# Seven block products for the experts' first layer in a graph and mixture-of-experts kernel

## The edit

From the second group on (48 of the 56 units) the first layer is computed from 7 products of 128 by 128 by 448 instead of 8, in the Winograd form of Strassen's scheme. Both operands are cut in four: the weights by halves of input and output channels, the inputs by halves of channels and nodes. Sums of weight blocks (`S1`, `S2`, `S4`, and one made in place) are made once on VectorE, during the first group; sums of input blocks (`T1`, `T2`, `T4`, and one in place) four times 448 columns for each group, in `node(7)`. The 7 products are single matmuls, each into its own use of a bank. Their sums are made by VectorE in five additions (`join`), three of 448 columns and two of 896, into `h1` and two further slots, in SBUF; ScalarE first copies product 0 out of its bank and then applies batch norm and relu in place, from SBUF.

The third layer of unit u-1 is moved into unit u, in pieces of 2, 2 and 3 blocks between the products (`tiles` on TensorE, `adds` on VectorE); only the last unit's stands behind it. The first group keeps 8 matmuls, except that its unit 7 has its third layer moved into unit 8. `node` is regrouped: k=0 keeps only the small factors, the rows are in k=1 and 2, the normalised rows in k=3, the router sums in k=3 to 7, the transpose in k=5, the input sums in k=7. The bias rows stay on VectorE, in other places. ScalarE's roots and exponentials move to between its two rounds of relus. The three functions `in_seven` below are TensorE's, ScalarE's and VectorE's, in this order, with `node` of VectorE ahead of the last.

```diff
-        FIRST_BIAS = {1: (0,), 3: (1,), 4: (2,), 5: (3,), 6: (4, 5, 6, 7)}
-        LATER_BIAS = {1: (3,), 5: (4,), 6: (5, 6, 7)}
-        EARLY = 3
+        FIRST_BIAS = {1: (0,), 3: (1,), 4: (2,), 5: (3,), 6: (4, 5, 6, 7)}
+        LATER_BIAS = {0: (0, 1), 1: (2,), 2: (3,), 3: (4,), 5: (5,), 6: (6,), 7: (7,)}
...
+                def in_seven(e, q, t):
+                    u = unit(e, t)
+                    s = in_blocks(u)
+                    def block(bank, weights, nodes):
+                        pe.matmul(ps_h[bank][:, 0:HN], weights, nodes, start=True, stop=True).then_inc(S["block_products"], 1)
+                    if e == 0:
+                        pe.wait_ge(S["turned"], ONE + t(1))
+                        pe.wait_ge(S["weight_sums"], ONE + 4)
+                        pe.wait_ge(S["input_sums"], ONE + t(4))
+                    pe.wait_ge(S["hidden_done"], ONE + u * HB + 3)
+                    block(0, w1[:, 0, e, 0:P], zt_at(q, 0, 0))
+                    block(1, w1[:, 1, e, 0:P], zt_at(q, 1, 0))
+                    pe.wait_ge(S["hidden_done"], ONE + u * HB + 4)
+                    block(2, S2[:, e, :], T2)
+                    block(3, w1[:, 0, e, P:2 * P], zt_at(q, 0, 1))
+                    tiles(u - 1, 0, 2)
+                    pe.wait_ge(S["first_copied"], ONE + s + 1)
+                    block(0, S1[:, e, :], T1)
+                    pe.wait_ge(S["joined"], ONE + JOINS * s + 1)
+                    block(1, w1[:, 1, e, P:2 * P], T4)
+                    tiles(u - 1, 2, 4)
+                    block(2, S4[:, e, :], zt_at(q, 1, 1))
+                    tiles(u - 1, 4, IB)
+                    pe.wait_ge(S["hidden_done"], ONE + u * HB + 7)
+                    for half in range(2):
...
+                def in_seven(e, q, t):
...
+                    act.wait_ge(S["block_products"], ONE + BP * s + 1)
+                    act.copy(first_product, ps_h[0][:, 0:HN]).then_inc(S["first_copied"], 1)
+                    for half, mh, joins in ((0, 0, 1), (1, 1, 3), (0, 1, 4), (1, 0, 5)):
+                        act.wait_ge(S["joined"], ONE + JOINS * s + joins)
+                        relu(0, half, mh, h1[:, mh, half * HN:(half + 1) * HN])
...
+                    elif k == 6:
+                        yield from logits(t, 35, 49)
+                        if t(1) == 1:
+                            dve.tensor_tensor(S1, w1_at(0, 1), w1_at(1, 1), ALU.add).then_inc(S["weight_sums"], 1)
...
+                    elif k == 7:
+                        if t(1) == 1:
+                            dve.wait_ge(S["hidden_products"], ONE + (E - 1) * HB + 4)
+                            dve.tensor_tensor(w1_at(0, 1), w1_at(0, 0), w1_at(0, 1), ALU.subtract).then_inc(S["weight_sums"], 1)
...
+                        dve.tensor_tensor(T4, zt_at(q, 1, 0), T2, ALU.subtract).then_inc(S["input_sums"], 1)
+                        yield
+                        yield from logits(t, 49, E * IB)
...
+                def in_seven(e, q, t):
...
+                    dve.wait_ge(S["first_copied"], ONE + s + 1)
+                    join(1, 3, slots[:, 0:5:4, :], ps_hs[:, 1:3, 0:HN], bc(first_product, 1, 2))
+                    join(2, 4, slots[:, 5, :], ps_h[3][:, 0:HN], slots[:, 4, :])
+                    adds(u - 1, 0, 2)
+                    join(3, 5, slots[:, 1:4:2, :], bc(ps_h[0][:, 0:HN], 1, 2), slots[:, 4:6, :])
+                    join(4, 6, slots[:, 2, :], ps_h[1][:, 0:HN], slots[:, 5, :])
+                    adds(u - 1, 2, 4)
+                    join(5, 7, slots[:, 1, :], ps_h[2][:, 0:HN], slots[:, 1, :])
+                    adds(u - 1, 4, IB)
+                    if e == 0:
+                        weights(q, t)
+                    for _ in work:
+                        pass
...
+                    for b in biases(t(1), e):
+                        bias(b, q, t)
```

## The program it belongs to

```python
w = softmax(mean(x, axis=0) @ Wr + br)              # a share per node and expert
h = relu(bn(einsum('bfd,edh->bfeh', x, W1) + b1))   # first layer,  256 -> 256, 8 experts
h = relu(bn(einsum('bfeh,ehk->bfek', h, W2) + b2))  # second layer, 256 -> 256
y = einsum('bfeh,ehd->bfed', h, Wo) + bo            # third layer,  256 -> 256
return einsum('bfed,fe->bfd', y, w)                 # weighted sum over the experts
```

## Baseline

| | us |
|---|---|
| median of 3 executions (3160.71 to 3164.39) | 3162.62 |
| the profiled execution, own time | 3162.66 |
| its span, first to last instruction | 3160.8 |
| PE busy, whole span | 2784.1 (88%) |
| DVE busy, whole span | 2263.5 (72%) |
| ACT busy, whole span | 1531.5 (48%) |
| POOL busy, whole span | 1492.5 (47%) |

### Its profile

One profiled execution on the slowest core, in us unless ns is written; L12 is line 12 of the kernel. 1 busy time (PEld: TensorE's weight loads), 2 busy tenths in 40 slices (PEclk: granted clock), 3 DMA queues, 4 the chain that ended last, 5 costly groups with the idle time before them and its releaser, 6 DMA issues. The chain is left out here.

```text
span 3160.8 us, 61838 instructions
## 1 busy us (share of the span) xinstructions
PE 2784.1 (88%) x18584; PEld 2125.7 (67%) x18584; DVE 2263.5 (72%) x6620; ACT 1531.5 (48%) x4018; POOL 1492.5 (47%) x1580
## 2 busy tenths in 40 slices
PE   7678788887878989899987888879999999999999
PEld 6566666666667877788766767766666666666665
DVE  7477777778777877778878888885766655656633
ACT  3355555555555656566655655653333332333332
POOL 0777777777777777777777777710000000000000
PEclk9788887888888988988888887889999999999999
DMA  9544444444444555555444444433011010101000
GB/s 306 146 121 125 121 125 121 125 121 125 121 118 131 140 142 135 142 137 142 133 125 129 121 128 126 125 104 101 12 36 36 12 35 12 35 12 35 12 12 12
DMA packets 208686, 315.91 MB, mean 100 GB/s; under 512 B 84449, under 2 KB 142818, under 8 KB 208226
## 3 DMA queue, kind: packets, MB, share of 16 engines
q0 software_dynamic: 75360, 212.42, 25.7%
q1 hardware_dynamic: 125250, 92.39, 9.7%
q10 hardware_dynamic: 7744, 7.15, 0.7%
HBM read 279.46 MB, written 26.86 MB: 97 GB/s over the span
## 5 line engine op out<-in xcount | busy, mean ns | idle before, releaser
L757 POOL DMA_INDIRECT xg<-edge_table,idx x1564 | 1487.0, 951 | 511.0 <-issue 501.9
L1063 PE MATMUL ps_y<-y,hotw 128*128 128x260 f32 x3512 | 854.0, 405 | 69.2 <-issue 67.6
L1063 PEld LDWEIGHTS ps_y<-y,hotw 128*128 128x128 f32 x3512 | 686.4, 202 | 214.9 <-issue 79.9
L1813 DVE SCALAR_TENSOR_TENSOR xg<-ps_ye,wts,xg 128x256 f32<-128x256 f32 x392 | 189.7, 484 | 400.1 <-PE ps_ye L1603 399.9
L915 ACT ACTIVATE y<-xg,w 128x65 f32 x1756 | 463.4, 337 | 7.2
L1295 DVE TENSOR_TENSOR y<-xg,ps_v 128x780 f32<-128x780 f32 x439 | 416.7, 959 | 8.7 <-DVE ps_v L1288 0.3
L1646 ACT ACTIVATE tables<-ps_h,bnb,bns 128x448 f32<-128x448 f32 x224 | 162.1, 724 | 495.3 <-PE ps_h L1593 495.3
L974 ACT CAST hotw<-hot 128x512 f32<-128x512 bf16 x439 | 266.6, 622 | 233.7 <-PE ps_y L1063 233.1
L1603 PE MATMUL ps_ye<-wo,xg 128*128 128x256 f32 x1568 | 352.6, 382 | 0.5 <-DVE xg L1813 0.5
L1593 PE MATMUL ps_h<-xg,w 128*128 128x448 f32 x896 | 348.1, 541 | 1.0 <-issue 0.5
L1593 PE MATMUL ps_h<-tables,w 128*128 128x448 f32 x896 | 345.9, 539 | 0.0
(11 more groups left out here) (285 smaller groups left out, 3103.6 us busy)
## 6 DMA issues: line engine op xcount, KB each, us to landing
xg<-edge_table,idx POOLq DMA_INDIRECT x1564
mix_rows<-kk SPq DMA_DIRECT2D x49, 257.0 KB
xg<-mix_rows SPq DMA_DIRECT2D x7, 1799.0 KB, 8.4
xb<-in_xt SPq DMA_DIRECT2D x50, 128.0 KB
xnk<-in_x SPq DMA_DIRECT2D x50, 128.0 KB
x<-in_x SPq DMA_DIRECT2D x7, 896.0 KB, 12.1
xt<-in_xt SPq DMA_DIRECT2D x7, 896.0 KB, 13.1
xb<-in_xt SPq DMA_DIRECT2D x24, 256.0 KB
```

The source lines that it names most:

```text
L757: pool.indirect_dma_start(xg[:, q * OCT + u, j, :], None, dr["table"], bass.IndirectOffsetOnAxis(ap=idx[o % IDX][:, c:c + 1], axis=0)).the ...
L1063: mm = pe.matmul(ps_y[v % 2][:, 0:RW], hotw[v % 2][:, j, :], y[v % 2][:, j, :], start=(j == 0), stop=(j == CH - 1))
L1813: dve.scalar_tensor_tensor(yb[q][:, j, :], ps_y[j % 2][:, 0:D], wts[q][:, j, e:e + 1], yb[q][:, j, :], ALU.mult, ALU.add).then_inc(S["expe ...
```

## Forecast, written ahead of the run

TensorE was taken as the bound, with VectorE 0.37 of the time free. 3162.7 - 36.1 (matmul) + 9.5 (VectorE excess) + 13.1 (stall) + 3 (clock) = 3152 us; range 3140 to 3175.

## On the chip

The edit saved 0.81% of the run time.

The changed kernel takes 3136.53 us (median of 4 runs, 3135.9 to 3138.17), the kernel before in the same rounds 3161.66 (3160.67 to 3164.39, 4 runs): ratio 0.9919, 95% interval 0.9907 to 0.9932. It is 25 us faster. I had forecast 3152, with a range that began at 3140, so the sign was right and the size wrong: the gain is more than twice the 10.5 us of my sum.

What follows compares the result with a forecast made beforehand.

Steps and rivals of the forecast that it cites:

- the VectorE excess: Groups 2 to 6: VectorE work above 8.9 us a unit delays TensorE, 1.9 us a group, 9.5 in five.
- The limit: VectorE's node work and bias rows per unit cost TensorE nothing up to 7.8 + 1.1 = 8.9 us.
- My chain from join 1 to addition 2: Joins 1 to 4 and additions 0 to 2, back to back on VectorE, take 4.97 us; block 4 needs addition 2.
- The work: VectorE's node work and bias rows at each expert's place, groups 2 to 6: 5.8 to 9.65 us, plus 0.2 for waits.
- The matmul: TensorE's first layer: one two-pass matmul fewer per unit, 0.752 us, 36.1 us in 48 units; unit becomes 17.40 us.
- The stall: TensorE waits once, before unit 8, for the input sums queued on VectorE after group 1: 13.1 us.
- The clock: After the stall before unit 8 TensorE's clock is low: 3 us lost, between 0 and 3.7.
- Joins: VectorE's additions of products: 0.62 us for 448 columns, 1.08 for 896, five taking 4.0 us a unit.
- lateness better covered: Rival: joins at lower bounds put the limit at 9.5, excess 2 us, no clock loss: 3142 us; chance 0.15.
- VectorE the bound: Rival: joins cost 1.36 and 0.68 us, limit 8.2, excess 32 us in five groups: 3175 us; chance 0.17.
- The rule of short idles: Rival: short idles between matmul groups repeatedly lower TensorE's clock, grant 0.9 in 40 units: some 3220 us; chance 3%.
- The rule of the empty pipe: VectorE's next operation waits for an empty pipe: a bias 3.35 instead of 2.9 us, five groups some 12 us slower.

Runs made afterwards that it cites:

- e2: Changed kernel plus one unread 256-column VectorE maximum behind the bias rows in every unit of groups 2 to 6; 3140.33 us, ratio 0.992.
- e3: Changed kernel plus one unread 1024-column VectorE maximum behind the bias rows in every unit of groups 2 to 6; 3158.87 us, ratio 0.9984.
- e4: Changed kernel with eight first-layer products again, no sums or joins, third layer still in pieces between products; 3165.89 us, ratio 1.0006.
- e1: Changed kernel with first-group bias rows moved to units 0 to 4, second group's weight and input sums made earlier; 3121.5 us, ratio 0.986.
- the two stall experiments: e7 and e6: changed kernel with four or two of unit 6's four bias rows moved earlier in the first group; 3123.71 and 3134.17 us.
- e7: Changed kernel with all four bias rows of unit 6 moved earlier in the first group, sums left in place; 3123.71 us, ratio 0.9881.
- e6: Changed kernel with two of unit 6's four bias rows moved earlier in the first group, sums left in place; 3134.17 us, ratio 0.9908.

## Review

### Why the prediction was wrong

**The step that failed is the VectorE excess, "the excess over 8.9 is 0, 0.35, 0.35, 0.1, 0, 0.95, 0, 0.1 ... 9.5 us in five".** It is 0. Both halves of the subtraction were off, in the same direction:

- The limit is 9.2 and not 8.9 (e2, e3). My chain from join 1 to addition 2 was 4.97 us by whole durations, and I had looked for the limit at block 4. The trace shows that instructions that don't wait for each other's results overlap: below, join 2 takes 0.62 but addition 0 starts 0.54 after it, two additions of 0.48 take 0.87 together, and join 3 starts before they end (2403.55, for 2403.64). From join 1 at 2401.04 to the end of addition 2 (2405.28 + 0.48) are 4.72 us. By that block 4, which starts 8.71 us after the unit's first product, would bind at some 7.8 + 8.71 - 2.51 - 4.72 = 9.3, an estimate; block 2, waiting for addition 0, binds a little earlier, at the 9.2 that e2 and e3 measure.
- The work is 0.3 to 0.7 lower in each place: 9.16 and not 9.85 for place 5, 8.74 and not 9.25 for place 1. I had used the overlap for bias rows and router sums, which I read as runs, but not at the seams, and I added 0.2 for wait points that the measured places don't show. A bias row that stands alone takes 2.74 (2398.30 to 2401.04); my 2.9 was a third of three rows on end, in which a step inside a row is 0.40 us and the one from row to row 0.58.

The margin is thin, though. The changed kernel behind place 5:

```profile
2391.40 0.48 DVE L1946 SCALAR_TENSOR_TENSOR xg<-ps_ye,wts,xg 128x256 f32<-128x256 f32 x1 [0.38 <-PE ps_ye L1642]
...
2396.34 2.04 DVE L1857 STREAM_TRANSPOSE xg<-xg 128x1792 f32<-128x1792 f32 x1
2398.30 2.82 DVE L1934 SCALAR_TENSOR_TENSOR xg<-bo,wts,xg 128x256 f32<-128x256 f32 x7
2401.04 1.09 DVE L1957 TENSOR_TENSOR tables<-ps_h,kvw 128x896 f32<-128x896 f32 x1
2402.23 0.62 DVE L1957 TENSOR_TENSOR tables<-ps_h,tables 128x448 f32<-128x448 f32 x1
2402.77 0.87 DVE L1946 SCALAR_TENSOR_TENSOR xg<-ps_ye,wts,xg 128x256 f32<-128x256 f32 x2
2403.55 1.81 DVE L1957 TENSOR_TENSOR tables<-ps_h,tables 128x896 f32<-128x896 f32 x2
2405.28 0.87 DVE L1946 SCALAR_TENSOR_TENSOR xg<-ps_ye,wts,xg 128x256 f32<-128x256 f32 x2
```

From 2391.88 to 2401.04 are 9.16 us. TensorE's first product of the unit began at 2397.21, join 1 is due 2.51 later, at 2399.72, and comes 1.32 late; nothing of it reaches TensorE. By the limit of 9.18, 0.02 us more and it would.

**The other terms.** *The matmul, -36.1:* right in size (0.75 in e4 and here), but the unit was 17.32 and not 17.40. I had taken 6.13 for the third layer out of a unit in which TensorE waits for the first addition ahead of block 2. Seven blocks without that wait take 6.04 (8, 8 and 12 passes: 1.73, 1.73, 2.59). The earlier trace rows has this wait, 50 times 0.2, and I read it as the proof that TensorE hardly waits, instead of as something that an order with products between the blocks removes. In the trace of the kernel before, the first pass of block 2 starts 0.30 us after the pass ahead of it, all others of the layer 0.22: the wait of 0.2 is one of the weight loads, and 0.08 of it reaches the passes. It is 4.0 us in 48 units. *The stall, +13.1:* 13.4, and e1 and the two stall experiments show its cause as I gave it. *The clock, +3:* 1.9; right in kind. *Joins:* 0.625 and 1.086, for 0.62 and 1.08.

So from 3152 to 3136: 9.5 the excess, 4.0 the hidden wait, 1.1 the clock, less 0.3 of stall, and 1.7 of an earlier and slightly slower start of unit 0, which is luck and not the change. Of the rivals the one that came nearest was "lateness better covered", 3142, which lacked the 4.0 and the early start. "VectorE the bound" is shown to be the other side of the same edge: e3, with 1.13 us more a unit, gives back 20 us of the 25. The clock did not fall in the groups: the grant was 1.00 from 2300 us to the end, and in e3 too, where TensorE idled for up to 0.45 us, six times. The rule of short idles (the Trainium skill, "TensorE: Matmul & The Clock Gate", "A second HAM failure mode: psum-queue depth-cycling") had nothing to act on in the changed kernel, whose TensorE has no idle time in the groups, and e3's short waits did not bring it about. And VectorE's overlap holds at the joins too: an addition starts 0.08 us before the end of the join ahead of it. Only where a join needs the result of the one before does it start later, 1.19 us after a join of 1.09. The rule of the empty pipe that I had weighed (the Trainium skill, "VectorE: DVE Perf Modes", "The DRAIN you can't avoid") would have the first case start no earlier than the end of the join. But the same section adds that a next operation that is not held starts earlier, which I had left out, and these rows agree with that. The second case can't tell, since the join waits for the semaphore of the one before. (By the rule my own places come to 14 us in five groups, not 12.)

### What to carry to other kernels

When work is put on a second engine that had slack, write down, unit by unit, when each result is due and how late it may be, and read the durations as distances between starts in a row of the trace, not as sums of single durations: here 0.3 us too little in the limit and 0.3 to 0.7 too much in the work made 9.5 us out of nothing. And ask of every wait on the way which one binds first: here it was not the one that I had named. A wait of 0.2 us that recurs in each unit of the bound engine is a term of the sum when the order around it changes. And a one-off at a boundary is worth as much as the change itself: 15 of 40 us went into a queue that could be emptied by moving its work to earlier units, where VectorE had room.

### What the runs showed of the hardware

In these profiles the length of TensorE's stall hardly changes what the clock costs afterwards, once there is a cost. After 1.23 us of idle the loss was 0.1 us and the grant stayed at 1.00 (e7), after 7.10 us 1.6, after 13.4 us 1.9, and after only 3.74 us 2.0 (e4); each is one execution. In the changed kernel, in windows of 2 us, the grant was at 0.50 from 2282 us, in the middle of the stall, and at 1.00 again from 2296, with the products resumed at 2291.41. In e4 it fell after TensorE had resumed work at 2287.20 (windows of 2 us; TensorE's busy time and count first, the grant is the third number from the end):

```profile
2284.00:2286.00 2.00, 0.00 (x0) 0.00 (x0) 1.97 (x12) 0.23 (x1) 0.00 (x0) 1.00 0.00 0
2286.00:2288.00 2.00, 0.80 (x3) 0.69 (x4) 1.47 (x5) 0.00 (x0) 0.00 (x0) 0.90 0.00 0
2288.00:2290.00 2.00, 2.00 (x7) 1.55 (x6) 0.48 (x1) 0.00 (x0) 0.00 (x0) 0.50 0.00 0
2290.00:2292.00 2.00, 2.00 (x6) 1.19 (x5) 0.48 (x1) 0.00 (x0) 0.00 (x0) 0.74 0.00 0
2292.00:2294.00 2.00, 2.00 (x11) 1.54 (x10) 0.48 (x1) 1.55 (x2) 0.00 (x0) 1.00 0.00 0
```

0.50 is 1.2 GHz. So in e4 a stall that was over before the grant fell was still paid for. Two smaller ones: a relu whose input lies in the joined sums instead of in a bank takes 760 ns on ScalarE where the one from the bank takes 724, and the start of the experts wanders by 4.7 us from execution to execution with the same code ahead of it, more than several of the effects measured here. It comes from further ahead: the last matmuls of `attend` end at 2118.00 in e4 and at 2122.66 in e6, 11.6 us ahead of unit 0 in both.
